# Two adapter layers on eight cores: the first four products by units of the contraction

### What does this kernel compute?

```python
x = x + einsum('bnr,bor->bno', einsum('bni,bri->bnr', x, B[id0]), A[id0])      # layer 0, rank 16
x = x + (x @ W.T + bias) + scale[id1] * (x @ a[id1].T) @ b[id1].T              # layer 1, rank 16
```

### Which lines change?

The first four products (strips 0 to 3 of the block A11) all run by units of two contraction tiles. Their weights come into first_raw and first_ops, which lie where xs3 and xa22 are later, in transfers of two chunks by two tiles (256 KB). For each unit TensorE does its six matmuls for each of the four strips. Unit 0 runs on A0 columns that were set to zero; after it A0's first two tiles are written there, and in the last unit 6 matmuls of 16 columns for each strip (24 in all) add what was left out. GpSimd adds the four identities, and issues the gathers of layer 1's adapters after the second and the fourth. The warm-up has 28 matmuls. From product 4 on the ring of three buffers goes as before, and ScalarE, VectorE and TensorE get another order: the step on layer 1's up-projection (up_raw) comes before the second half of A12, and product 7 before the turn of the cross term. Some late steps change places too (not shown): the stores of a strip are issued after the loads of the next but one, and a few sums and splits swap.

```diff
-WARM_UP = 15
+WARM_UP = 28
 
...
+        first_raw = at("first_raw", xs3_at, [P, FIRST, KQ, P])
+        first_ops = at("first_ops", xa22_at, [P, FIRST, 2, KQ, P], F32R)
 
...
+        A0_TILES = [(xa11, slice(2, KQ), slice(2, KQ)), (xa11, slice(0, 2), slice(0, 2)),
+                    (xa12, slice(0, KQ), slice(KQ, KC))]
+
+
...
+            def load_first(u, pair):
+                k = slice(2 * u, 2 * u + 2)
+                at_ = slice(2 * pair, 2 * pair + 2)
+                chunks = w_t[early_chunk(2 * pair):early_chunk(2 * pair + 1) + 1:2 * QUARTERS, :, k]
+                sp.dma_start(first_raw[:, at_, k], chunks.rearrange("s p k c -> p s k c")
+                             ).then_inc(first_landed[u][pair], 16)
 
             def load_raw(j):
-                if j >= RAW:
-                    sp.wait_ge(w_ready, j - RAW + 1)
-                sp.dma_start(w_raw[:, j % RAW], w_t[early_chunk(j)]).then_inc(raw_landed[j % RAW], 16)
+                if j >= FIRST + RAW:
+                    sp.wait_ge(w_ready, j - FIRST - RAW + 1)
+                sp.dma_start(w_raw[:, ring(j)], w_t[early_chunk(j)]).then_inc(raw_landed[ring(j)], 16)
 
...
             for u in range(UNITS):
-                load_w0(u)
                 load_x(0, u)
-            load_raw(1)
-            load_raw(2)
+                load_first(u, 0)
+                load_first(u, 1)
+            load_raw(4)
             sp.dma_start(ids_up1[:].rearrange("p a b -> p (a b)"), ids_in[HALF:P]).then_inc(ids_up1_landed, 16)
             load_x(1, 0)
             load_x(1, 1)
-            load_raw(3)
+            load_raw(5)
             load_x(1, 2)
             load_x(1, 3)
-            load_raw(4)
+            load_raw(6)
...
-            def round_w0(u):
-                act.wait_ge(w0_landed[u], 16)
-                if u == 0:
-                    act.wait_ge(first_diagonal_added, 1)
-                nc.scalar.copy(w_ops[:, 0, 0, 2 * u:2 * u + 2], w_raw[:, 0, 2 * u:2 * u + 2]
-                               ).then_inc(w0_rounded, 1)
+            def round_first(u, pair):
+                k = slice(2 * u, 2 * u + 2)
+                at_ = slice(2 * pair, 2 * pair + 2)
+                act.wait_ge(first_landed[u][pair], 16)
+                if u // 2 == pair:
+                    act.wait_ge(first_diagonal_added, u + 1)
+                nc.scalar.copy(first_ops[:, at_, 0, k], first_raw[:, at_, k]).then_inc(first_rounded, 1)
 
             def round_w(j):
                 raw_wait(act, j)
                 if early_diagonal(j):
                     act.wait_ge(diagonal_added, early_diagonals(j))
-                if j >= OPS:
+                if j >= FIRST + OPS:
                     act.wait_ge(product_done, early_slot_free(j))
-                nc.scalar.copy(early_slot(j)[:, 0], w_raw[:, j % RAW]).then_inc(w_rounded, 1)
-
-            def round_A0(half):
-                to = (xa11, xa12)[half]
+                nc.scalar.copy(early_slot(j)[:, 0], w_raw[:, ring(j)]).then_inc(w_rounded, 1)
+
+            def round_A0(n):
+                to, k, from_ = A0_TILES[n]
                 act.wait_ge(ba0_landed, 16)
-                nc.scalar.copy(to[:, :, 0, H:HX], adp[:, 1, half * KQ:(half + 1) * KQ]).then_inc(A0_rounded, 1)
+                if n == 1:
+                    act.wait_ge(first_unit_done, 1)
+                nc.scalar.copy(to[:, k, 0, H:HX], adp[:, 1, from_]).then_inc(A0_rounded, 1)
 
...
             for u in range(UNITS):
-                round_w0(u)
                 round_a11(u)
+                round_first(u, 0)
                 if u == 1:
                     round_A0(0)
-            round_w(1)
-            round_w(2)
+                round_first(u, 1)
+            round_A0(1)
+            round_w(4)
             round_down(0)
             round_down(1)
-            round_A0(1)
-            save_p1(0)
-            round_w(3)
+            round_A0(2)
             round_a12(0)
             round_a12(1)
-            save_p1(1)
-            round_w(4)
+            for s in range(FIRST):
+                save_p1(s)
+            round_w(5)
+            round_up1()
             round_a12(2)
             round_a12(3)
-            save_p1(2)
-            round_w(5)
-            act.wait_ge(A0_ready, 1)
+            round_w(6)
+            seed_z2()
+            act.wait_ge(A0_ready, 2)
             nc.scalar.copy(xs1[:, :, :, H:HX], xa11[:, :, :, H:HX].bitcast(F32)).then_inc(A0_s1_copied, 1)
-            save_p1(3)
-            seed_z2()
-            round_w(6)
             save_p1(4)
             round_w(7)
-            round_up1()
             save_p1(5)
+            round_w(8)
             round_z0(0)
-            round_w(8)
...
             for u in range(UNITS):
-                rest_w0(u)
                 rest_a11(u)
+                rest_first(u, 0)
                 if u == 1:
                     rest_A0(0)
-            rest_w(1)
-            rest_w(2)
-            rest_down(0)
-            rest_down(1)
+                rest_first(u, 1)
             rest_A0(1)
             dve.wait_ge(ids_up1_landed, 16)
             nc.vector.tensor_tensor(rows_up1[:, 0:1], ids_up1[:, 0, 2:3], ids_up1[:, 1, 2:3], ALU.mult
@@ -821,30 +836,32 @@
             dve.wait_ge(rows_up1_scaled, 1)
             nc.vector.tensor_tensor(rows_up1[:, 1:2], rows_up1[:, 0:1], ids_up1[:, 2, 2:3], ALU.add
                                     ).then_inc(rows_up1_ready, 1)
-            rest_w(3)
+            rest_w(4)
+            rest_down(0)
+            rest_down(1)
+            rest_A0(2)
             rest_a12(0)
             rest_a12(1)
-            rest_w(4)
+            rest_w(5)
+            rest_up1()
             rest_a12(2)
             rest_a12(3)
-            rest_w(5)
+            rest_w(6)
             sum_s(S3, 0)
-            rest_w(6)
             sum_s(S3, 1)
             rest_w(7)
-            rest_up1()
+            rest_w(8)
             rest_z0(0)
             copy_c()
-            rest_w(8)
...
+            for u in range(UNITS):
+
+                at_ = first_raw[:, u, 2 * u]
+                pool.wait_ge(first_landed[u][u // 2], 16)
+                nc.gpsimd.tensor_tensor(at_, at_, ident[:], ALU.add).then_inc(first_diagonal_added, 1)
+                if u == 1:
+                    pool.indirect_dma_start(adp[:, 2].rearrange("p k r -> p (k r)"), None, a1_in,
+                                            bass.IndirectOffsetOnAxis(ap=rows[:, 1, 1:2], axis=0)
+                                            ).then_inc(a1_landed, 16)
+            pool.wait_ge(rows_up1_ready, 1)
+            pool.indirect_dma_start(up_raw[HALF:P], None, up_in,
+                                    bass.IndirectOffsetOnAxis(ap=rows_up1[:, 1:2], axis=0)
+                                    ).then_inc(up1_landed, 16)
+            for j in range(FIRST, len(EARLY)):
                 if early_diagonal(j):
                     s = EARLY[j][1]
-                    at_ = w_raw[:, j % RAW, 2 * s % KQ]
+                    at_ = w_raw[:, ring(j), 2 * s % KQ]
                     raw_wait(pool, j)
                     nc.gpsimd.tensor_tensor(at_, at_, ident[:], ALU.add).then_inc(diagonal_added, 1)
-                if j == RAW:
-                    pool.wait_ge(rows_up1_ready, 1)
-                    pool.wait_ge(product_done, 1)
-                    pool.indirect_dma_start(up_raw[HALF:P], None, up_in,
-                                            bass.IndirectOffsetOnAxis(ap=rows_up1[:, 1:2], axis=0)
-                                            ).then_inc(up1_landed, 16)
...
-                pe.wait_ge(A0_ready, 1)
-                for k in range(KQ):
-                    if k % 2 == 0:
-                        if k < KQ - 2:
-                            pe.wait_ge(w0_ready, k // 2 + 1)
-                        else:
-                            pe.wait_ge(w_ready, 1)
-                        pe.wait_ge(a11_ready, k // 2 + 1)
-                    last = product_step(early_bank(0), w_ops[:, 0], xa11, k, slice(0, HX), True, True)
-                last.then_inc(product_done, 1)
+                pe.wait_ge(A0_cleared, 1)
+                for u in range(UNITS):
+                    pe.wait_ge(a11_ready, u + 1)
+                    if u == 1:
+                        pe.wait_ge(A0_ready, 1)
+                    elif u == UNITS - 1:
+                        pe.wait_ge(A0_ready, 2)
+                    for s in range(FIRST):
+                        if s % 2 == 0:
+                            pe.wait_ge(first_ready, 2 * u + s // 2 + 1)
+                        for k in (2 * u, 2 * u + 1):
+                            last = product_step(early_bank(s), first_ops[:, s], xa11, k, slice(0, HX), True, True)
+                        if u == UNITS - 1:
+
+                            for k in (0, 1):
+                                last = product_step(early_bank(s), first_ops[:, s], xa11, k, slice(H, HX), False, False)
+                            last.then_inc(product_done, 1)
+                    if u == 0:
```

(175 more changed lines are left out.)

### What did one profiled run look like?

The page is one execution under the profiler, slowest core; times in us unless marked ns, Lnnn a source line. Parts: engine busy times, 40 slices in busy tenths (PEclk is TensorE's granted clock), DMA queues, the critical chain, the costliest instruction groups (busy, mean ns, idle before and its releaser), DMA issues.

```text
span 218.3 us, 3731 instructions; the slowest of 8 cores (211.6 to 218.3 us)
## 1 busy us (share of the span) xinstructions
PE 197.8 (91%) x1491; PEld 188.9 (87%) x1491; DVE 150.2 (69%) x180; ACT 103.0 (47%) x164; POOL 22.5 (10%) x32
## 2 busy tenths in 40 slices
PE   7277999579999999999869999999899999999993
PEld 5176999569898989999869999899799999999993
DVE  1447844789868987879996891991995886772102
ACT  2348634694546834844373453453453542641101
POOL 4002000424300006002002001001001001000000
PEclk9969999999999999999997999999999999999998
DMA  3999999647980079178078284274182391100102
GB/s 35 268 293 331 243 260 350 221 127 193 287 285 27 24 168 278 38 140 285 11 155 281 72 211 180 67 236 172 54 302 88 78 349 56 48 3 24 48 3 72
DMA packets 16897, 34.73 MB, mean 159 GB/s; under 512 B 2000, under 2 KB 10704, under 8 KB 16816
## 3 DMA queue, kind: packets, MB, share of 16 engines
q1 hardware_dynamic: 16672, 33.58, 51.3%
q0 software_dynamic: 208, 0.92, 1.5%
HBM read 30.29 MB, written 4.19 MB: 158 GB/s over the span
## 4 chain that ended last, share of the span: by engine, by line
PE 45%; DMA 23%; DVE 13%; SPq 7%; issue 6%; ACT 3%; POOL 1%; DVEq 0%; ACTq 0%; POOLq 0%
PE bank L960 13%; PE bank L962 13%; PE bank L964 13%; DMA quads<-w_t 12%; DMA w_raw<-w_t 11%; DVE w_ops L649 3%; DVE quads L781 3%; SPq L293 2%; PE bank L1010 2%; DVE xs L649 2%; PE bank L973 2%; SPq L305 1%; ACT w_ops L411 1%; SPq L355 1%; DVE ops_a L649 1%
## 5 line engine op out<-in xcount | busy, mean ns | idle before, releaser
L960 PE MATMUL bank<-xa,w_ops 128*128 128x272 f32 (+1 forms) x152 | 45.8, 301 | 8.9 <-DVE xa L649 5.4
L962 PE MATMUL bank<-xa,w_ops 128*128 128x272 f32 (+1 forms) x152 | 45.0, 296 | 0.0
L964 PE MATMUL bank<-xa,w_ops 128*128 128x272 f32 (+1 forms) x152 | 44.9, 296 | 0.0
L960 PEld LDWEIGHTS bank<-xa,w_ops 128*128 128x128 f32 x152 | 30.0, 197 | 10.0 <-DVE xa L649 5.8
L960 PE MATMUL bank<-xs,w_ops 128*128 128x256 f32 (+1 forms) x120 | 34.7, 289 | 0.0
L964 PE MATMUL bank<-xs,w_ops 128*128 128x256 f32 (+1 forms) x120 | 34.3, 286 | 0.0
L962 PE MATMUL bank<-xs,w_ops 128*128 128x256 f32 (+1 forms) x120 | 34.3, 285 | 0.0
L649 DVE TENSOR_TENSOR w_ops<-w_raw,w_ops 128x1024 fp32r<-128x1024 f32 (+1 forms) x22 | 23.9, 1088 | 11.9 <-ACT w_ops L411 10.3
L962 PEld LDWEIGHTS bank<-xa,w_ops 128*128 128x128 f32 x152 | 30.2, 199 | 0.0
L964 PEld LDWEIGHTS bank<-xa,w_ops 128*128 128x128 f32 x152 | 30.0, 197 | 0.0
L781 DVE TENSOR_TENSOR quads<-quads 128x1024 f32<-128x1024 f32 x16 | 19.6, 1228 | 14.5 <-POOL quads L954 14.5
(11 more groups left out here) (109 smaller groups left out, 421.0 us busy)
## 6 DMA issues: line engine op xcount, KB each, us to landing
quads<-w_t SPq DMA_DIRECT2D x32, 512.0 KB, 7.4
w_raw<-w_t SPq DMA_DIRECT2D x15, 512.0 KB, 6.6
x_raw<-x_t SPq DMA_DIRECT2D x16, 256.0 KB, 8.5
out_t<-stage SPq DMA_DIRECT2D x32, 128.0 KB, 1.9
w_raw<-w_t SPq DMA_DIRECT2D x4, 128.0 KB, 6.3
ids<-ids_in SPq DMA_DIRECT2D x1, 4.5 KB, 2.1
adp<-ba_in,rows POOLq DMA_INDIRECT x1, 8.0
adp<-a_in,rows POOLq DMA_INDIRECT x1, 8.5
```

The lines of the kernel that those rows point to most:

```text
L960: nc.tensor.matmul(bank_[:, at_], op[:, 0, k], x_op[:, k, 0, at_], start=fresh and k == 0, stop=False, skip_group_check=not fresh)
L962: nc.tensor.matmul(bank_[:, at_], op[:, 0, k], x_op[:, k, 1, at_], start=False, stop=False, skip_group_check=not fresh)
L964: return nc.tensor.matmul(bank_[:, at_], op[:, 1, k], x_op[:, k, 0, at_], start=False, stop=stop and k == KQ - 1, skip_group_check=not fresh)
```

### How fast was the old version?

| what | value |
| --- | --- |
| three runs, median (lowest to highest) | 221.96 us (221.14 to 234.37) |
| the profiled execution's own time, and its span | 220.12 us, 218.3 us |
| spans of the 8 cores | 211.6 to 218.3 us, mean granted clocks 0.969 to 0.984 |
| PE busy, DVE busy, ACT busy, POOL busy | 197.8, 150.2, 103.0, 22.5 us |
| HBM read and written | 30.29 MB and 4.19 MB |
| first product's first matmul, last matmul; second product's first | 12.26 us, ends 16.93 us; 18.46 us |
| distance of two matmuls in a row of 128x272: at 13.1 us, at 18.7 us | 0.22 us (13.11 to 13.33), 0.13 us (18.69 to 18.82) |
| DVE busy in 50 to 60, 60 to 70, 70 to 90, 90 to 110 us | 9.34, 8.04, 17.25, 17.80 us |
| DMA share in 10 to 15, 15 to 20, 20 to 25 us | 0.96, 1.03, 0.90 |
| up_raw: from its issue to its landing; ScalarE's step on it; VectorE's | 10.9 us; 2.00 us from 37.93; 2.34 us from 39.96 |
| adp (B and A0 of layer 0, and A of layer 1): issue to landing | 8.0 and 8.5 us |

### What happened to the run time?

New time over old: 1.0319, so slower.

The changed kernel takes 228.87 us (median of 10 runs, 227.71 to 229.35) against 221.99 us for the kernel before beside it: a ratio of 1.0319, with a 95% interval of 1.0287 to 1.0351. It is slower by about 7 us. The forecast was 217.4 us. The profiled execution took 227.64 us, the slowest core's span is 225.8 us (218.3 before), and the spans of all cores are 222.6 to 225.8 us (211.6 to 218.3 before). The mean granted clocks are 0.944 to 0.976. On the chip of the last three experiments the granted clock of cores 0 to 3 was about 0.9 in the kernel before too (mean granted clocks of 0.89 to 0.93), so there the cores 4 to 7 are compared.

The account below looks back on a forecast made before the run. The prediction took TensorE to bound the program, held up by operands where the change acts. Gains of 2.7 us net and most of 3.8 us, summed as 6.5, less about 2 given back, took 221.96 to 217.4 us (range 214.8 to 220.3).

Parts of the forecast that it names:

- The start of unit 0 at about 10 us: First product: unit 0 starts at about 10 us, just behind the warm-up of 28, 2.3 us earlier than before.
- The strongest way to slower: Weights in 1 KB pieces stretch units by 4 us, up_raw stalls the queue 3 more: about 224 us; slower by over 2%: 0.04.
- No fall of the clock: Between 10 and 15 us the granted clock no longer falls to 0.70, a gain of about 1.3 us.
- 24 small matmuls cost 2.4 us: Adding what unit 0 left out takes 24 small matmuls, estimated at 0.1 us each, about 2.4 us in all.
- A net gain of 2.7 us from the first part: First four products: earlier start, steady clock and no 1.5 us wait, less the small matmuls, net 2.7 us.
- The two later waits of 3.8 us go: Cross term and its turn: moving up1 ahead and a seventh product before the turn removes most of 3.8 us.
- 2 us given back at up_raw and VectorE: About 2 us lost: up_raw's step stands ahead of half of A12, and busy VectorE can't follow an earlier TensorE.

Follow-up runs that it names:

- the last three experiments: Changed kernel with up_raw's step put back, 237.79 us; with that and the packed copy, 221.93 us; with that and matmuls on zeros in the gaps, 231.89 us.

### Why was the prediction wrong?

The main cause of the 7 us is where the weights of the first four products lie in HBM. They are read as 1 KB pieces at a distance of 4 KB, and come at 68 GB/s from 5 to 10 us on the slowest core, where the kernel before moved 262 GB/s. On that core the rate stays under 190 GB/s up to 30 us. The last unit then starts at 31.5 us, and TensorE, idle in between, does most of what follows at half clock: the projection behind the four products starts at 42.0 us instead of 27.6 us. With nothing changed but a packed copy of these weights as the source (as many packets, the same transfers), the rate from 5 to 10 us was 288 GB/s. That kernel as a whole still took 234.06 us, because some cores were granted a clock of 0.81 from 50 us on; the four cores that kept the full clock had spans of 213.7 to 216.4 us. With that copy, and the step on up_raw put back behind product 7, the slowest of cores 4 to 7 (the four whose clock was undisturbed, on a chip that granted the others about 0.9 in either kernel) had a median span of 213.05 us, against 218.1 us for the kernel before and 226.85 us with that step put back but the weights read as in the change. All eight cores together took 221.93 us there, against 224.41 us for the kernel before.

Point by point:

- **The start of unit 0 at about 10 us, and the units behind it as fast as TensorE takes them.** This is the step that failed. The forecast took the rate of the kernel before as given, where two thirds of each unit were x and only 128 KB were pieces of weights; in the change each unit has 256 KB of x and 512 KB of such pieces. Unit 0 started at 11.85 us, not much too late, but unit 1 came at 20.56 us and unit 3 at 31.48 us. Seen beside the changed kernel, the trace of the kernel before has a sign of it: its first 128 KB of weights, issued at 1.19 us, were not there before 7.18 us, while after the change the first 256 KB of x, issued at the same time, were there by 4.96 us. With the packed copy and the step on up_raw put back, the start itself came as forecast: unit 0 began at 9.33 to 10.50 us on the eight cores, straight behind the warm-up.
- **The strongest way to slower named the right transfers and the wrong size.** It had 1 KB pieces stretch the units by 4 us and gave 224 us; the projection behind the four products came 14.4 us late, with the half clock in it, and the time was 228.9 us. The reason was also not the number of packets, which the packed copy left as it was. Cutting each transfer in two of one chunk each gave no gain (230.0 us), so it isn't the pairing of chunks 2 MB apart either.
- **No fall of the clock.** The forecast booked 1.3 us of gain for a clock that stays up. It does between 10 and 15 us (1.00 instead of 0.70), but with the gaps between the units it is 0.51 between 30 and 40 us. With the gaps filled by matmuls on zeros, and up_raw's step put back in both kernels, the slowest undisturbed core took 221.95 us instead of 226.85 us, so the clock's part is 4.9 us. The Trainium skill ("TensorE: Matmul & The Clock Gate", section "HAM oscillation — how this bites in real kernels") describes this: waits for data that throttle the clock again and again, which the fillers here confirm.
- **24 small matmuls cost 2.4 us.** Right at full clock: with the packed copy and the step put back six of them took 0.59 us (25.21 to 25.80 us), 2.4 us in all. At half clock six took 1.13 us (40.90 to 42.03 us), 4.5 us in all.
- **A net gain of 2.7 us from the first part.** Even with the data in time it was smaller. With the packed copy and the step put back the projection behind the four products began at 25.8 to 26.9 us on seven cores. On the eighth it began at 30.4 us, after 1.4 us of waiting for the last unit and with a clock of 0.65 from 20 to 30 us. The kernel before has 27.6 us on its slowest core, 26.3 to 27.5 us on six others and 29.7 us on one. So on most cores the gain at this point is about 1 us.
- **The two later waits of 3.8 us go.** These are the waits at the turn of the cross term (2.3 us) and at the cross term (1.5 us). In the changed kernel neither is left on the slowest core, but that core reaches them some 17 us late, so this is no test of the step. With both holds gone (the late weights and the early step on up_raw) the wait at the cross term was gone on cores 4 to 7, and up to 1.3 us of the 2.3 us at the turn was left. TensorE of the changed kernel's slowest core is busy 10.0 of 10 us between 50 and 60 us and idles 1.8 us from 110 to 160 us, where it idled 3.2 us before. This is a part of what is won back: 16.9 us late at the projection's second half (52.5 against 35.6 us), the changed kernel is 7.5 us late at the end.
- **2 us given back at up_raw and VectorE.** On the slowest core of the changed kernel up_raw took 11.9 us from issue to use and held nothing up. One other core, which came to the projection at 33.2 us, waited 6.0 us for A12 behind it. Putting the step back alone left 226.85 us for the slowest of the undisturbed cores, against 226.4 us for the same cores of the changed kernel, on another chip. Where the data came in time it cost more: with the packed copy alone seven cores waited 4.7 to 7.6 us for A12 behind it. The slowest core at full clock ended at 216.4 us then, and at 213.05 us with the step put back, on another chip. That is about 3 us at the end, where 2 us had been given for this and VectorE together.

The sum would have been 217.4 us; what the chip gave, with the two holds gone, is 5.05 us less than before on undisturbed cores, close to the 4.5 us of the forecast. That agreement is in good part luck: the first part gave about 1 us instead of 2.7, the rest was won later in the kernel by steps that no run took apart, and up_raw's step had to be moved back.

What stays open: why these addresses are slow. The packed copy changed the pitch, the length of the pieces in HBM and the place of the data together, and no run changed one of them, or the number of cores that read, by itself. The Trainium skill ("DMA: Bandwidth & Descriptors", section "Latency and other measured facts") reports that DMA slows where the pitch of rows in HBM is a large power of two, and advises to lay tiles out contiguously. The packed copy agrees with the advice (68 to 288 GB/s), but the figures there are for pitches of 512 KiB and more, and the pitch here is 4 KB.

### What carries over to other kernels?

When a load is cut into smaller units so that work can start earlier, look at how each unit lies in memory: take the rate of just such a transfer from the trace (issue to landing of the first one) and not the mean of its neighbours, and pack a copy where the host arranges the array anyway. Units that arrive more slowly than TensorE uses them cost twice here, by the wait and by the half clock behind it (4.9 us). And before a step with a slow gather is moved ahead of operands in an in-order queue, compare its landing with the moment at which those operands are wanted, in the kernel as it will be.

### What was not expected of the hardware?

Two things. First, the slow reads depend on more than the program: in one execution of the kernel with split transfers core 2 moved 273 GB/s from 5 to 10 us and core 4 moved 74 GB/s, and core 2 was done 14.3 us earlier (214.0 against 228.3 us). What set core 2 apart isn't known. Second, with the packed copy alone, cores were granted a clock of 0.81 from 50 us to the end, neither of the two levels (core 6):

```profile
70.00:90.00 20.00, 20.00 (x133) 18.26 (x133) 16.38 (x23) 11.46 (x22) 0.00 (x0) 0.81 0.22 63
```

It makes 133 matmuls where a core at 1.00 makes 150 in the same stretch. The Trainium skill ("TensorE: Matmul & The Clock Gate", section "Seeing it yourself") tells of a limit on peak current at 13/16 of the full clock that takes a whole die when several cores run dense matmuls. 13/16 is the 0.81 measured, but in the profiled execution it was cores 2 and 3 of one die and 6 and 7 of the other, so the rule's "whole die" isn't what this run shows. What set it off in this kernel wasn't tried.
